# Selective scan on turned blocks: GpSimd scales ahead of its additions, with a product of two tensors

**Trace summary.** How to read it: one execution, slowest core, us unless ns; L and a number is a source line. 1 busy time by engine, 2 the same in 40 slices (tenths; PEclk the granted TensorE clock), 3 DMA queues, 4 the chain that set the end, 5 groups by cost and what they waited for, 6 DMA issues and landing times.

```text
span 2495.2 us, 37851 instructions
## 1 busy us (share of the span) xinstructions
PE 1947.0 (78%) x13204; PEld 1451.6 (58%) x13281; DVE 1530.2 (61%) x4044; ACT 1172.0 (47%) x2531; POOL 1028.0 (41%) x1500
## 2 busy tenths in 40 slices
PE   6999957999956999655654554459999999997991
PEld 4888834666624555422543444437878888775661
DVE  4867476466665556465655444457888888775333
ACT  2356736344447343275644524316555555553330
POOL 3247831022131112100533433436676767764444
PEclk9999978999958899856866777789999999998996
DMA  6124410000000300000000000041111111106543
GB/s 249 43 93 135 162 68 1 2 2 1 28 1 1 147 2 2 36 1 0 1 1 0 1 0 0 1 162 39 48 46 39 56 39 39 59 22 221 110 138 103
DMA packets 57693, 130.93 MB, mean 52 GB/s; under 512 B 6657, under 2 KB 23553, under 8 KB 55521
## 3 DMA queue, kind: packets, MB, share of 16 engines
q1 hardware_dynamic: 52656, 115.80, 13.5%
q0 software_dynamic: 4560, 12.46, 2.3%
q10 hardware_dynamic: 288, 0.26, 0.0%
HBM read 100.31 MB, written 26.08 MB: 51 GB/s over the span
## 4 chain that ended last, share of the span: by engine, by line
PE 40%; issue 13%; POOL 8%; DVE 7%; ACT 4%; DMA 1%; SPq 0%; POOLq 0%; DVEq 0%; ACTq 0%
PE ps L2727 4%; POOL W L2604 4%; PE ps L2749 3%; PE ps L2773 3%; PE ps L3179 3%; PE ps L2781 2%; PE ps L2718 2%; PE ps L2709 2%; PE ps L2710 2%; PE ps L1072 2%; PE ps L1112 2%; PE ps L2737 2%; PE ps L2790 1%; PE ps L1139 1%; PE ps L1092 1%
## 5 line engine op out<-in xcount | busy, mean ns | idle before, releaser
L2288 PE MATMUL ps<-C,W 128*128 128x128 f32 x512 | 107.0, 375 | 197.7 <-issue 153.5
L2434 DVE TENSOR_TENSOR_SCAN K<-W,ps 128x512 f32<-128x512 f32 x128 | 152.4, 1211 | 162.1 <-PE ps L2288 135.4
L2288 PEld LDWEIGHTS ps<-C,W 128*128 128x128 f32 x512 | 90.7, 200 | 216.0 <-issue 211.2
L3037 POOL TENSOR_TENSOR K<-K 128x512 f32<-128x512 f32 x128 | 145.1, 1134 | 146.8 <-DVE K L2834 146.7
L1305 ACT ACTIVATE K<-ps 128x768 f32<-128x768 f32 (+1 forms) x128 | 110.7, 865 | 152.7 <-PE ps L1112 150.9
L2977 ACT ACTIVATE K<-ps,K 128x256 f32<-128x256 f32 x128 | 60.8, 475 | 213.5 <-DVE K L2818 213.5
L237 POOL TENSOR_SCALAR Z<-Z 128x1 f32<-128x1 f32 x80 | 19.0, 237 | 326.4 <-DVE Z L232 326.4
L2829 DVE TENSOR_SCALAR K<-ps,K 128x128 f32<-128x128 f32 x384 | 130.9, 404 | 27.0 <-POOL K L3054 26.5
L1350 POOL CAST K<-K 128x8 bf16<-128x8 f32 x64 | 15.0, 234 | 290.5 <-issue 156.5
L2727 PE MATMUL ps<-K 128*128 128x256 f32 x512 | 131.8, 380 | 0.7 <-ACT K L2996 0.7
L1256 DVE TENSOR_REDUCE K<-ps 128x2 f32<-128x256 f32 x192 | 98.0, 552 | 41.7 <-PE ps L1092 40.4
(11 more groups left out here) (526 smaller groups left out, 5864.0 us busy)
## 6 DMA issues: line engine op xcount, KB each, us to landing
W<-split_weights SPq DMA_DIRECT2D x32, 768.0 KB, 4.3
split_weights<-W SPq DMA_DIRECT2D x40, 384.0 KB, 2.6
W<-in_m SPq DMA_DIRECT2D x32, 256.0 KB, 4.6
results<-K SPq DMA_DIRECT2D x63, 128.0 KB, 2.4
W<-split_weights SPq DMA_DIRECT2D x1, 5376.0 KB, 16.9
W<-in_wproj SPq DMA_DIRECT2D x16, 256.0 KB, 3.0
W<-in_m SPq DMA_DIRECT2D x32, 128.0 KB, 5.6
W<-split_weights SPq DMA_DIRECT2D x1, 3072.0 KB, 20.6
```

The lines of the kernel that those rows point to most:

```text
L2288: o = t.e.transpose(self.ps[1 + m % 3][:, b * 128:(b + 1) * 128], self.scaled[S % 2][:, b, i * 128:(i + 1) * 128], self.g.ident)
L2434: e.tensor_tensor_scan(self.st[m % 6], self.a[m % 4], ps[1 + m % 3][:, :], 0.0, ALU.mult, ALU.add).then_inc(*sig.up("m scan"))
L3037: e.tensor_tensor(Pv, Pv, st[:, 4:6].unsqueeze(2).to_broadcast([128, 2, 256]), ALU.mult).then_inc(*sig.up("x scaled"))
```

**Timings so far.**

| what | value |
|---|---|
| median of three runs | 2499.41 us (2495.97 to 2501.86) |
| profiled execution, its time / its span | 2497.36 us / 2495.2 us |
| PE busy | 1947.0 us (78%) |
| DVE busy | 1530.2 us (61%) |
| ACT busy | 1172.0 us (47%) |
| POOL busy | 1028.0 us (41%) |
| first and last start of GpSimd's scaling, L2604 | 1185.4 us, 1600.0 us |

**Reference program.**

```python
def _L3_attn_ref(x, W_in, conv_w, conv_b, W_x, W_dt, b_dt, A_log, D, W_out):
    ...
    dt = jax.nn.softplus(dt_in @ W_dt + b_dt)
    A = -jnp.exp(A_log)
    def step(h, ins):
        u_t, dt_t, B_t, C_t = ins
        dA = jnp.exp(dt_t[:, :, None] * A)
        h = dA * h + dt_t[:, :, None] * B_t[:, None, :] * u_t[:, :, None]
        y_t = jnp.einsum('bds,bs->bd', h, C_t)
        return (h, y_t)
    ...
    y = jnp.swapaxes(yT, 0, 1) + xc * D
    y = y * jax.nn.silu(z)
    return y @ W_out
```

**Change tried.** GpSimd's loop runs one turn longer. In each turn the scaling for step `S + 2` now stands first, and the additions behind it are those of step `S - 1` in place of step `S`. The scaling is a product of two tensors, with the column of B repeated along the row, in place of a product of a tensor and a scalar per partition. The waits of each instruction are on the same counts as before.

```diff
-        for S in range(-2, 32):
-            if S >= 0 and S % 16:
-                h = S // 16
-                for j, b in enumerate(self.BY_ACT):
-                    k = len(self.BY_ACT) * (S - 1 - h) + j
-                    acc = self.acc[h][:, b, :]
-                    p.wait_ge(sig["m taken act"], len(self.BY_ACT) * S + j + 1)
-                    p.wait_ge(sig["m added"], k - len(self.BY_ACT) + 1)
-                    e.tensor_tensor(acc, acc, self.part[k % 3], ALU.add).then_inc(*sig.up("m added"))
+        for S in range(-2, 33):
             if S + 2 < 32:
                 h, s = divmod(S + 2, 16)
                 for b in (2, 3):
                     p.wait_ge(sig["m kept"], self.number["turn", h, 3] + 1)
                     p.wait_ge(sig["m bu"], 4 * S + 4)
-                    e.tensor_scalar(self.scaled[S % 2][:, b, :], self.dtuT[h][:, b, :], self.BC[h][:, b, s:s + 1], None,
-                                    ALU.mult).then_inc(*sig.up("m scaled pool"))
+                    e.tensor_tensor(self.scaled[S % 2][:, b, :], self.dtuT[h][:, b, :],
+                                    self.BC[h][:, b, s:s + 1].to_broadcast([128, 512]), ALU.mult).then_inc(*sig.up("m scaled pool"))
+            if S >= 1 and (S - 1) % 16:
+                h = (S - 1) // 16
+                for j, b in enumerate(self.BY_ACT):
+                    k = len(self.BY_ACT) * (S - 2 - h) + j
+                    acc = self.acc[h][:, b, :]
+                    p.wait_ge(sig["m taken act"], len(self.BY_ACT) * (S - 1) + j + 1)
+                    p.wait_ge(sig["m added"], k - len(self.BY_ACT) + 1)
+                    e.tensor_tensor(acc, acc, self.part[k % 3], ALU.add).then_inc(*sig.up("m added"))
```

**Forecast.** No engine was full: a ring of waits set the scan's pace, afterwards VectorE and ScalarE would. The scan's 419 us would become 150 + 125 = 275, so 2499 - 144 = 2355 us, between 2315 and 2405.

**Outcome.** Change in run time: -7.1%.

| what | before | after |
|---|---|---|
| median | 2500.33 us (2495.97 to 2501.86, 4 runs) | 2320.11 us (2316.72 to 2329.76, 4 runs) |
| ratio | | 0.9288, 95% interval 0.9258 to 0.9318 |
| span of the profiled execution | 2495.2 us | 2317.3 us |
| DVE busy | 1530.2 us (61%) | 1532.3 us (66%) |
| POOL busy | 1028.0 us (41%) | 998.1 us (43%) |

Three marks that both traces have split the span: the first scan, VectorE's first weighting of the second half, and the last scan. (The cut between the halves in the earlier trace rows, at 1389 us, lies 11 scans ahead of the second of these marks.)

What follows compares the result with a forecast made beforehand.

Steps and rivals of the forecast that it cites:

- The ring of waits: In each scan step, 5.6 us of GpSimd additions and scaling lie in series; scaling first, they run beside the other engines.
- The price of the product: GpSimd's scaling as a product of two tensors: about 1.25 us in place of 1.55, no longer mattering in the new order.
- the time of the scan after the change: Both halves of the scan: 150 us for the first and 125 for the second, in place of 419 us together.
- the forecast's 6.4: One step of the scan: four scans of 1.21 us and two weightings make some 6.4 us.
- TensorE's clock: In the scan's halves, TensorE's busy 108 and 113 us, taken at clock 0.73 and 0.72, would shrink if it rose.
- the sum: Whole kernel: 419 - 275 = 144 us go from the scan, nothing behind it gives them back; 2499 - 144 = 2355 us.
- The way to a slower end: GpSimd's product costing over 5.3 us through the repeated column; at 6 us, 2541 us; chance of slower 0.03.

**Why the prediction was right, and where a term was off.**

**The ring of waits is the main cause, and the prediction had it.** It said that GpSimd's 2.49 us of additions and 3.10 us of scaling lay in series in each step, and that with the scaling first they would run beside the other engines. From step 17 to step 30 a step fell from 13.9 to 6.8 us on the mean, in the last steps to 5.75 us, and the scan from 417.4 to 251.5 us. With the new order and the old scaling the kernel took 2325.26 us, against 2494.58 us for the kernel before on the same chip: GpSimd did as much work as before, and the gain was there. With the old order and the new product it took 2461.73 us. With the scaling first, and behind it the additions of step S rather than of S - 1, it took 2323.64 us, so the scaling needs one step more of lead and not two. With the changed kernel and only a wait added, which holds the scaling for S + 2 until ScalarE has weighted the first block of step S, it took 2396.41 us; part of that is a side effect, ScalarE waiting for buffers that the later additions free.

**The price of the product did not matter for the changed order.** The prediction put it at 1.25 us in place of 1.55 and called it unimportant. The median was 1.04 us, so it was cheaper than forecast. It was worth 33 us in the old order, where it stood in the ring, and nothing that the runs can tell apart in the new one: 2320.11 us with it and 2325.26 us without, at ratios to the kernel before whose intervals overlap (0.9258 to 0.9318 and 0.9302 to 0.9353).

**The mis-sized term is the time of the scan after the change, the second half above all.** The prediction estimated 150 us for the first half and 125 for the second, on the ground that engines in order with few banks would not be full. Its cut lay 11 scans ahead of the second half's first weighting; cut there, the halves took some 142 and 111 us, and cut at that weighting 154.5 and 97.0. Either way it is some 252 in place of 275 us. VectorE was nearly full: busy for 86.17 us of those 97.0, and without idle time in the last six steps. There a step took 5.75 us and not the forecast's 6.4. Four scans of 1.21 us and two weightings of 0.73 add up to 6.3 us, but the profile's records of successive instructions overlap: a weighting starts 1.13 us after a scan of 1.21 us. Of the 35 us by which the kernel came in below the forecast, some 22 are in the scan and 12 outside it, 14.0 gained ahead of it and 2.0 lost behind it.

**TensorE's clock rose, which the prediction mentioned and did not put into its sum.** Its mean rose from 0.74 to 0.96 of the upper level (2.4 GHz) in the second half, where the idle stretches of 6.48 us ahead of its turning went away. In the old order a step at 1.00 took 10.18 us and one at 0.61 took 13.09, which suggests that part of what the ring cost came by the lower clock. The two steps also differ in the work around them, so the 2.9 us between them is no clean price of the clock. An estimate from two rows says that the steady steps of the new order need the higher clock: TensorE was busy for 6.61 us in the step at 0.61, more than the 5.75 us that a steady step now takes, and for 4.35 us in that one at 1.00. No run changed the clock alone, so its part of the gain stays open.

**What the sum did not have is 14.0 us ahead of the scan.** The profiled execution after the change came to its first scan that much earlier, in code that is the same. The first scaling is about 1 us of it, since the first two products take 2.08 us in place of 3.12. Of the rest 5.5 us lie in one stretch, told below, and some 7 are spread over the code ahead of it and behind it; the cause stays open. Behind the scan little was given back: 887.9 us before and 889.9 after.

**The way to a slower end** was a product of 5.3 us and more. It took 1.04 us, a fifth of that.

**What to carry to other kernels.**

Where no engine is full, look for the ring: follow one item from wait to wait until the same instruction comes round again, add up its pieces, and ask over how many steps it closes. An engine that is busy 41% of the time can hold every step up if two of its jobs stand in the wrong order, the one that feeds the next step behind the one that ends this step. Giving the feeding job one step more of lead was enough here (2323.64 us), so no cheaper instruction was needed (2325.26 us without it). The floor that the steady steps reached here was the busiest engine's, 5.75 us read as start to start.

**What the runs showed of the hardware that was not expected.**

**A product with a repeated column beats a product with a scalar on GpSimd.** On 128x512 float32 the median was 1.04 us for the product of two tensors with the column repeated, 1.56 us for the tensor by a scalar per partition, and 1.27 us for the addition of two full tensors. The Trainium skill, GPSIMD Engine Reference, section 4.1, calls operations with one input roughly line-rate and those with two inputs about twice as slow as on VectorE. The addition agrees: VectorE took 0.69 us for a two-tensor instruction of this shape with GpSimd idle. The tensor by a scalar does not: VectorE's first instruction of the convolution, of that form, took 0.54 us against GpSimd's 1.56. Of the two scalings it is the form with one tensor that is slower here, and the measurement decides for these forms.

**GpSimd and VectorE took longer side by side where no operand of VectorE's was in PSUM.** The three instructions of the convolution for the second half took 0.54, 0.75 and 0.75 us when GpSimd was idle. In the changed kernel, in a stretch of the first half, the timeline shows:

```profile
1190.91 2.22 POOL L2596 TENSOR_TENSOR W<-K 128x512 f32<-128x512 f32 x2 [5.26 <-PE ps L2288]
1191.15 1.09 DVE L2452 TENSOR_SCALAR K<-K,C 128x512 f32<-128x512 f32 x1
...
1192.27 1.41 DVE L2455 SCALAR_TENSOR_TENSOR K<-K,C 128x512 f32<-128x512 f32 x1
...
1193.10 3.38 POOL L2605 TENSOR_TENSOR W<-W,K 128x512 f32<-128x512 f32 x2
...
1193.72 1.63 DVE L2457 SCALAR_TENSOR_TENSOR K<-K,C 128x512 f32<-128x512 f32 x1
...
1200.17 0.75 DVE L2457 SCALAR_TENSOR_TENSOR K<-K,C 128x512 f32<-128x512 f32 x1
```

Beside GpSimd's work the three took 1.09, 1.41 and 1.63 us, and the two additions 3.38 in place of 2.51; alone, the last took 0.75. The scans and the weightings, which read PSUM, kept their 1.21 and 0.73 us beside GpSimd. It is a few us in all here: VectorE was busy for 132.60 us of the first half, and with the old scaling in the new order for 126.76, where the half took 149.8 in place of 154.5 us. These are one profiled execution each, so whether the product, cheaper on GpSimd, costs VectorE more than it saves is not shown.

**TensorE's clock differed in code that did not change.** From 650 to 780 us, in the same view by stretch, the kernel before and then the one after:

```profile
650.00:780.00 130.00, 88.34 (x745) 51.71 (x748) 93.36 (x246) 76.24 (x116) 32.79 (x90) 0.72 0.04 14
```

```profile
650.00:780.00 130.00, 85.37 (x742) 51.52 (x741) 93.69 (x249) 78.15 (x117) 35.90 (x98) 0.79 0.04 14
```

The granted clock was 0.72 and 0.79. From the last products of the stage ahead of this stretch to the first of the one behind it 126.5 us passed before (655.8 to 782.3) and 121.0 after (651.7 to 772.7): 5.5 of the 14.0 us by which the first scan came earlier. Another 4.1 us had come by its start. In the six profiled executions it went with the order: the clock of this stretch was 0.72 and the first scan came at 1189.9 and 1190.0 us in the two kernels with the additions first, and 0.79 to 0.80 and 1175.9 to 1181.2 us in the four with the scaling first. With one execution of each, and the same code in the stretch, why it should stays open.
